# Edge layers of a graph network: 11 of 16 message rows fetched and 5 picked, in place of 12 and 4

### What does this kernel compute?

```python
def _egnn_conv(x, src, dst, edge_attr, W_msg, W_edge, W_root, b):
    msg = x[src] @ W_msg + edge_attr @ W_edge        # 53125 x 96
    agg = jax.ops.segment_max(msg, dst, num_segments=x.shape[0])
    agg = jnp.where(jnp.isneginf(agg), 0.0, agg)
    return agg + x @ W_root + b

c1 = leaky_relu(_egnn_conv(X, src, dst, edge_attr, W1_msg, W1_edge, W1_root, b1))
c2 = leaky_relu(_egnn_conv(c1, src, dst, edge_attr, W2_msg, W2_edge, W2_root, b2))
```

### Which lines change?

The second group of four in every chunk fetches two columns and picks two; the other groups stay at three and one. So a chunk has 11 indirect DMAs in place of 12, and 5 picked columns (250 pick matmuls) in place of 4 (200). DVE's one-hots between the scan steps of the second group are twice as wide. The index tile holds all 16 columns, the broadcast load of source rows is 5 x 128 columns in place of 4 x 128, and the SBUF area lent to the edge layers (saved to DRAM before them and restored after) has 13125 columns in place of 11265; `row_i` moves into unused columns of the weights.

```diff
--- before
+++ after
@@ -28,10 +28,14 @@
 HALF = CH // 2
-FETCHED = Q - 1
-ROWS = NQ * FETCHED
+FETCHES = (3, 2, 3, 3)
+ROWS = sum(FETCHES)
+PICKS = CH - ROWS
+FIRST_ROW = [sum(FETCHES[:q]) for q in range(NQ)]
+FIRST_PICK = [sum(Q - f for f in FETCHES[:q]) for q in range(NQ + 1)]
+PICKED = [q * Q + i for q, f in enumerate(FETCHES) for i in range(f, Q)]
 SCANNED = 2 * CH
-LENT = 11265
+LENT = 13125
 BIG = 3.0e38
@@ -96,10 +100,10 @@
         top = sb("top", [P, NG + 3], F32)
-        idx_ring = sb("idx_ring", [P, 2, ROWS], I32)
+        idx_ring = sb("idx_ring", [P, 2, CH], I32)
         table_scale = weights[:, 11 * D:11 * D + 4]
         bound = weights[:, 11 * D + 4:11 * D + 6]
-        row_i = sb("row_i", [P, J + 1], I32)
+        row_i = weights[:, 11 * D + 6 + J:11 * D + 6 + J + J + 1].bitcast(I32)
         win_i = sb("win_i", [P, WG], I32)
@@ -167,11 +171,11 @@
 
-        pick = lent_columns(NQ * J * P // 2).bitcast(F16).rearrange("p (a j e) -> p a j e", a=NQ, j=J)
+        pick = lent_columns(PICKS * J * P // 2).bitcast(F16).rearrange("p (a j e) -> p a j e", a=PICKS, j=J)
         slot_id = lent_columns(J * P // 2).bitcast(F16).rearrange("p (j e) -> p j e", j=J)
         running = lent_columns(CH * D).rearrange("p (t d) -> p t d", d=D)
-        own_slot = lent_columns(NQ * P).bitcast(F16).rearrange("p (z a e) -> p z a e", z=2, a=NQ)
-        src_row = lent_columns(NQ * P).bitcast(I32)
+        own_slot = lent_columns(PICKS * P).bitcast(F16).rearrange("p (z a e) -> p z a e", z=2, a=PICKS)
+        src_row = lent_columns(PICKS * P).bitcast(I32)
         attr = lent_columns(Q * P)
@@ -358,7 +362,7 @@
 
-                sp.dma_start(src_row, src_t[columns].unsqueeze(0).to_broadcast([P, NQ * P])).then_inc(s_src_row, 16)
+                sp.dma_start(src_row, src_t[columns].unsqueeze(0).to_broadcast([P, PICKS * P])).then_inc(s_src_row, 16)
 
@@ -372,10 +376,10 @@
                         sp.wait_ge(s_pickc, 1)
-                        load_src(slice(0, NQ * P))
+                        load_src(slice(0, PICKS * P))
                         load_attr(slice(0, P))
                         sp.wait_ge(s_own, 1)
-                        load_src(slice(NQ * P, 2 * NQ * P))
+                        load_src(slice(PICKS * P, 2 * PICKS * P))
                 run_t = run_d[n][0:EP, :].rearrange("(p t) d -> p (t d)", t=T)
@@ -387,7 +391,7 @@
                         sp.wait_ge(s_own, it * 2 + (n * NCH + z + 2))
-                        load_src(bass.ds(it * (2 * NQ * P) + (z + 2) * NQ * P, NQ * P))
+                        load_src(bass.ds(it * (2 * PICKS * P) + (z + 2) * PICKS * P, PICKS * P))
                         store(it, z, 0)
@@ -494,9 +498,11 @@
                         pool.sem_inc(s_turn, 1)
-                        for r in range(ROWS):
-                            gather(gathered[:, z, r, :], y_d[n], idx_ring[:, z, r:r + 1]
-                                   ).then_inc(s_gat[z][r // FETCHED], 16)
+                        for q in range(NQ):
+                            for i in range(FETCHES[q]):
+                                t = q * Q + i
+                                gather(gathered[:, z, FIRST_ROW[q] + i, :], y_d[n], idx_ring[:, z, t:t + 1]
+                                       ).then_inc(s_gat[z][q], 16)
 
@@ -669,15 +675,18 @@
                         for q in range(NQ):
-                            pe.wait_ge(s_pick, it * (2 * NQ) + (n * NCH * NQ + z * NQ + q + 1))
-                            for j in range(J):
-                                for k in range(2):
-                                    pe.matmul(bank[q][:, FETCHED * D:Q * D], pick[:, q, j, :], parts[:, j, k, :],
-                                              start=False, stop=False)
-                            pe.wait_ge(s_gat[z][q], it * (16 * FETCHED) + 16 * FETCHED * (n * (NCH // 2) + 1))
+                            f = FETCHES[q]
+                            for i in range(f, Q):
+                                a = FIRST_PICK[q] + i - f
+                                pe.wait_ge(s_pick, it * (2 * PICKS) + ((n * NCH + z) * PICKS + a + 1))
+                                for j in range(J):
+                                    for k in range(2):
+                                        pe.matmul(bank[q][:, i * D:(i + 1) * D], pick[:, a, j, :], parts[:, j, k, :],
+                                                  start=False, stop=False)
+                            pe.wait_ge(s_gat[z][q], it * (16 * f) + 16 * f * (n * (NCH // 2) + 1))
                             for k in range(2):
-                                mm = pe.matmul(bank[q][:, 0:FETCHED * D], ident16,
-                                               gathered[:, z, q * FETCHED:(q + 1) * FETCHED, k * D:(k + 1) * D],
+                                mm = pe.matmul(bank[q][:, 0:f * D], ident16,
+                                               gathered[:, z, FIRST_ROW[q]:FIRST_ROW[q] + f, k * D:(k + 1) * D],
                                                start=False, stop=(k == 1))
@@ -781,16 +790,14 @@
 
-                        act.wait_ge(s_pick, it * (2 * NQ) + NQ * (n * NCH + z + 1))
+                        act.wait_ge(s_pick, it * (2 * PICKS) + PICKS * (n * NCH + z + 1))
                         own(z, it * 32 + 16 * (n * NCH + z + 3))
...
             def index(z, columns):
-                act.activation(idx_ring[:, z, :].rearrange("p (q i) -> p q i", q=NQ),
-                               src_i[:, columns].rearrange("p (q i) -> p q i", i=Q)[:, :, 0:FETCHED],
-                               ACT.Copy).then_inc(s_idx, 1)
+                act.activation(idx_ring[:, z, :], src_i[:, columns], ACT.Copy).then_inc(s_idx, 1)
 
@@ -993,8 +1000,10 @@
                                     dve.wait_ge(s_own, it * 2 + (n * NCH + z + 2))
-                                piece = one_hots(1 - z, q, i * J // Q, (i + 1) * J // Q)
-                                if i == Q - 1:
+                                k = Q - FETCHES[q]
+                                a, part = FIRST_PICK[q] + i * k // Q, i % (Q // k)
+                                piece = one_hots(1 - z, a, part * J * k // Q, (part + 1) * J * k // Q)
+                                if part == Q // k - 1:
                                     piece.then_inc(s_pick, 1)
@@ -1275,8 +1284,8 @@
             dve.wait_ge(s_own, 1)
-            for q in range(NQ):
-                one_hots(0, q, 0, J).then_inc(s_pick, 1)
+            for a in range(PICKS):
+                one_hots(0, a, 0, J).then_inc(s_pick, 1)
 
@@ -1373,7 +1382,7 @@
     src = _np.concatenate([src, src[:, :2 * CH]], axis=1)
-    src_t = src.reshape(P, NCH + 2, NQ, Q)[:, :, :, Q - 1].transpose(1, 2, 0)
+    src_t = src.reshape(P, NCH + 2, CH)[:, :, PICKED].transpose(1, 2, 0)
     ea = ea.reshape(P, NCH, NQ, Q, DE).transpose(1, 2, 4, 3, 0)
```

### What does the profiler show before the change?

The page is one execution under the profiler, slowest core; times in us unless marked ns, Lnnn a source line. Parts: engine busy times, 40 slices in busy tenths (PEclk is TensorE's granted clock), DMA queues, the critical chain, the costliest instruction groups (busy, mean ns, idle before and its releaser), DMA issues.

```text
span 1594.9 us, 43586 instructions
## 1 busy us (share of the span) xinstructions
PE 1155.4 (72%) x17621; PEld 1065.6 (67%) x17621; DVE 1035.0 (65%) x2490; ACT 310.7 (19%) x627; POOL 728.9 (46%) x726
## 2 busy tenths in 40 slices
PE   1056778985877777777656877777777609989998
PEld 0045678964766776766646777776776509989898
DVE  7699973555777777777714677777777765573322
ACT  0599973131000000000022000000000000001111
POOL 4300000004777777777664777777777660000000
PEclk9999997986999999999956899999999958999999
DMA  5300004002444444444422444444444450000000
GB/s 138 82 1 1 1 9 177 8 27 60 120 118 120 119 119 119 119 119 120 116 48 76 119 119 119 120 120 121 118 124 118 121 178 1 1 1 2 1 7 25
DMA packets 60461, 128.97 MB, mean 81 GB/s; under 512 B 17467, under 2 KB 20012, under 8 KB 59372
## 3 DMA queue, kind: packets, MB, share of 16 engines
q1 hardware_dynamic: 36860, 88.57, 17.9%
q0 software_dynamic: 23536, 39.47, 11.5%
HBM read 76.72 MB, written 51.25 MB: 80 GB/s over the span
## 4 chain that ended last, share of the span: by engine, by line
POOL 40%; PE 24%; issue 18%; DVE 6%; ACT 6%; DMA 5%; ACTq 1%; POOLq 0%; DVEq 0%; SPq 0%
POOL HL L440 38%; PE psall L611 16%; PE psall L647 4%; ACT weights L839 4%; DMA HL<-y_d,idx_ring 3%; POOL A L440 2%; PE psall L628 2%; PE psall L542 1%; DVE G L922 1%; ACT A L849 1%; DMA A<-dst_rows,row_i 1%; ACT XT L766 1%; PE psall L553 1%; PE psall L679 0%; DMA HL<-run_d,weights 0%
## 5 line engine op out<-in xcount | busy, mean ns | idle before, releaser
L440 POOL DMA_INDIRECT HL<-y_d,idx_ring x624 | 639.1, 1024 | 243.3 <-issue 183.4
L675 PE MATMUL psall<-G,A 128*128 128x96 f16 x10400 | 521.4, 215 | 0.0
L675 PEld LDWEIGHTS psall<-G,A 128*128 128x128 f16 x10400 | 505.4, 103 | 15.3 <-issue 2.7
L969 DVE TENSOR_TENSOR A<-A 128x768 f16<-128x768 f16 (+1 forms) x836 | 480.3, 575 | 0.0
L988 DVE SCALAR_TENSOR_TENSOR A<-A,reset,psall 128x96 f32<-128x96 f32 x832 | 256.6, 308 | 228.8 <-PE psall L679 228.6
L611 PE MATMUL psall<-HL,A 128*128 128x192 f16 x3125 | 269.5, 250 | 56.1 <-DMA A<-lent_d 39.0
L611 PEld LDWEIGHTS psall<-HL,A 128*128 128x128 f16 x3125 | 267.8, 139 | 57.0 <-DMA A<-lent_d 39.2
L679 PE MATMUL psall<-HL,A 128*128 128x288 f16 x416 | 90.2, 300 | 194.2 <-DMA HL<-y_d,idx_ring 193.1
L679 PEld LDWEIGHTS psall<-HL,A 128*128 128x128 f16 x416 | 25.8, 100 | 216.6 <-DMA HL<-y_d,idx_ring 216.2
L953 DVE TENSOR_REDUCE G<-psall 128x96 f32<-128x192 f32 x125 | 43.4, 356 | 167.8 <-PE psall L611 166.9
L553 PE MATMUL psall<-X 128*128 128x125 f16 x640 | 59.7, 248 | 88.5 <-DVE X L1161 88.5
(11 more groups left out here) (191 smaller groups left out, 815.9 us busy)
## 6 DMA issues: line engine op xcount, KB each, us to landing
run_d<-A SPq DMA_DIRECT2D x104, 384.0 KB
A<-in_src_t SPq DMA_DIRECT2D x54, 256.0 KB
A<-in_edge_attr SPq DMA_DIRECT2D x53, 256.0 KB
HL<-y_d,idx_ring POOLq DMA_INDIRECT x624
lent_d<-A SPq DMA_DIRECT2D x1, 5632.5 KB, 19.8
A<-lent_d SPq DMA_DIRECT2D x5, 1126.5 KB, 5.3
X<-in_x SPq DMA_DIRECT2D x2, 1200.0 KB, 6.2
y_d<-G SPq DMA_DIRECT2D x10, 240.0 KB, 2.0
```

The costliest lines, as they stand in the source:

```text
L440: return pool.indirect_dma_start(out=dest, out_offset=None, in_=table, in_offset=bass.IndirectOffsetOnAxis(ap=index, axis=0))
L675: pe.matmul(bank[q][:, FETCHED * D:Q * D], pick[:, q, j, :], parts[:, j, k, :], start=False, stop=False)
L969: return dve.tensor_tensor(pick[:, a, first:last, :], own_slot[:, z, a, :].unsqueeze(1).to_broadcast([P, last - first, P]), slot_id[:, fir ...
```

### What were the times without the change?

| | before |
|---|---|
| time, median of 3 runs | 1586.79 us (1585.36 to 1591.58) |
| the profiled execution: its own time, its span | 1597.27 us, 1594.9 us |
| PE matmul busy | 1155.4 us (72%) |
| DVE busy | 1035.0 us (65%) |
| POOL busy | 728.9 us (46%) |
| ACT busy | 310.7 us (19%) |
| indirect DMAs of the edge layers, POOL | 624, 639.1 us |
| one-hot and other matmuls of the pick line, PE | 10400, 521.4 us |
| the chain that ended last | POOL 40%, PE 24%, issue 18% |

### Did it help?

New time over old: 1.0463, so slower.

| | before | after |
|---|---|---|
| median time | 1589.18 us (1585.36 to 1593.3, 4 runs) | 1662.97 us (1661.4 to 1663.81, 4 runs) |
| ratio, 95% interval | | 1.0463 (1.0431 to 1.0494) |
| span of the profiled execution | 1594.9 us | 1661.0 us |
| first to last scan step of the edge layers | 384.5 to 1273.3 us | 382.2 to 1339.8 us |
| PE, DVE, POOL busy | 1155.4, 1035.0, 728.9 us | 1269.2, 1115.0, 697.1 us |

The last scan step comes 66.5 us later (1339.8 - 1273.3), and the whole span is 66.1 us longer. From its first to its last scan step, each edge layer took 412.7 and 412.0 us before and takes 449.8 and 445.8 us after, so all of the loss lies in the edge layers. The first row is the second edge layer by busy time, answering to the earlier trace rows (a stretch that begins later, since the layer does), with the same columns.

The account below looks back on a forecast made before the run. The prediction took PE, nearly level with POOL, to bound the edge layers at about 14.8 us per chunk, down from 15.8 us; 1.0 us less over 52 chunks saves 52 us, giving 1536 us, range 1514 to 1562 us.

Parts of the forecast that it names:

- The step that failed: Edge-layer chunk: with gathered rows and banks doubled, the slower engine's mean sets the pace, about 14.8 us, with small gaps.
- The saving on POOL: Edge-layer chunk: one indirect DMA fewer takes POOL from 15.8 us to 11 x 1.32 = 14.5 us.
- The lower end of the range: 1514 us, given as POOL's full saving of 1.3 us per chunk, 68 us.
- The rival: Edge layers: fuller PE gets the low clock longer, 16.9 us per chunk, ending near 1645 us; slower by over 0.5%: 0.06.
- an indirect DMA on POOL: Edge layers: each takes 1.32 us, 1.02 us busy and 0.30 us of issue, with hardly a wait.
- the pace of 14.8 us in my sum: Edge-layer chunk: the pace passes from POOL to PE at about 14.8 us, 1.0 us less than before.
- DVE's 13.2 us per chunk: Edge-layer chunk: 25 more one-hot blocks at 66 ns bring DVE from 11.6 to 13.2 us, staying behind.
- the larger lent area and the moved tiles: Around the edge layers: larger lent area, one more one-hot per layer and wider source load, off path or about 1 us.
- my 14.7 us: Edge-layer chunk: 50 more pick matmuls, 2.5 us, bring PE from 12.2 to 14.7 us at mean granted clock 0.92.

### Why was the prediction wrong?

The change takes one of 12 indirect DMAs out of every chunk of 16 columns and gives PE a fifth picked column, with wider one-hots on DVE between the scan steps of the second group. I predicted 1536 us, since POOL would fall to 14.5 us per chunk and PE would set the pace at 14.8 us; the kernel took 1663 us, 4.6% more than before.

**The main cause: a ring of waits through SP's order, lengthened by the change.** The edge attributes have a single tile. SP loads it for the next chunk only after it has issued the store of the first eight columns' running maximum, and that store waits for the scan of group two. So one turn runs: attribute matmuls, picks of groups one and two on PE (9.6 us up to the end of group two), four scan steps on DVE with one-hots between them (4.0 us), the store's issue (0.5 us), the attribute load (2.9 us), and the next chunk's attribute matmuls. The chain of waits shows one such turn at 17.06 us, against 15.9 us per chunk before. With only the attribute load moved ahead of the stores, the changed kernel took 1558.8 us in place of 1663.0 us, and PE's wait for the attributes, 2.8 us per chunk, was gone. The same move in the kernel before gained nothing (1590.8 us against 1584.2 us): there the ring was shorter than POOL's time.

**Both additions went into the ring.** The second group lies ahead of the store, so its matmuls and its one-hots both lengthen the ring. With the two-pick group last in the chunk and all work the same, the kernel took 1566.5 us. With the second pick left in group two and only its one-hots left out, it took 1553.7 us, and PE's waits for attributes fell from 2.8 to 1.7 us per chunk.

**The step that failed** was that "gathered rows and banks are doubled, so that the slower mean rules and short waits for a landing are absorbed". I compared the engines' totals per chunk, and had checked only what is doubled. The attribute tile isn't, and its reload hangs on a store in SP's order. The trace of before had it. SP's issues there (the store, then the attribute load) and the matmuls that use the load:

```profile
710.38 0.34 SPq L383 DMA_DIRECT2D run_d<-A  x1
711.01 0.34 SPq L357 DMA_DIRECT2D A<-in_edge_attr  x1
...
715.34 1.15 PE L668 MATMUL psall<-weights,A 32*128 32x96 f32 x32
```

The load was issued 4.3 us ahead of its matmuls, and in the trace after it takes 2.8 to 2.9 us from issue to landing. That leaves some 1.4 us of slack, an estimate. Between the attribute matmuls and the end of group two PE also waited for gathered rows, 1.4 us per chunk on average, which it hardly does after the change (0.1 us). The change put 2.1 us of matmuls (the second 50 picks) and 1.3 us of one-hots into the ring: the four scan steps of group two start 0.70 us apart before (723.99 to 726.08 us) and 1.12 us apart after (616.85 to 620.20 us), and the piece behind the fourth isn't waited for. The low clock behind PE's new wait added 1.3 us more.

**The saving on POOL was there, but not reached.** POOL did issue 11 in place of 12, but was idle 2.4 us per chunk waiting for indices that PE's late end releases. Nor did the pace pass to PE: with the ring cut POOL kept it, at 15.3 us per chunk against PE's 13.6 us. That this kernel's 1558.8 us lies in my range of 1514 to 1562 us is luck in part, since the pace came from POOL and not from PE. The lower end of the range was also off from its own account: POOL's full saving of 68 us gives 1519 us and not 1514 us.

**The rival had the right side and the wrong mechanism.** I feared that a fuller PE would be granted the low clock. The granted clock did fall, from 0.92 to 0.90 in the second edge layer, but with PE's waits: behind a 2.93 us wait, the 50 picks took 3.58 us in place of 2.29 us, at 1.2 GHz and not 2.4 GHz for most of that time (a granted clock of 0.62). With the ring cut PE was fuller, 89% busy, and its clock was 0.97. The Trainium skill, TensorE: Matmul & The Clock Gate, section "HAM oscillation — how this bites in real kernels", describes waits for a DMA between groups of matmuls after which each group starts at the low clock; this trace agrees, with 3.58 us behind the wait of 2.93 us, and behind every such wait in 410 to 770 us the picks took 3.1 to 4.2 us. With the wide one-hots left out and shorter waits, it was so in 11 chunks of 24 (2.30 us behind a wait of 1.53 us). The low clock cost 1.3 us of the turn shown, as a part of the ring. Without it the turn would be 15.8 us, an estimate (17.06 - 1.3), no longer than the 15.9 us of before. By this estimate the ring took the gain away, and the low clock in it made up most of the loss; no run shows the ring without the low clock.

**A term that was too low: an indirect DMA on POOL.** I took 1.32 us from start to start as fixed. With the ring cut it was 1.39 us, so 11 took 15.3 us in place of 14.5 us. Against the pace of 14.8 us in my sum that is 0.5 us per chunk, some 26 us in 52 chunks, and that kernel stayed 23 us above my 1536 us. The cause is DVE's extra work: with the ring cut and the wide one-hots left out, POOL's mean went from 1.087 to 1.027 us and the time from 1558.8 to 1525.7 us. The Trainium skill, SBUF — State Buffer, section "Who interferes with whom", says that a `tensor_tensor` with both inputs in SBUF, as the one-hots are, contends with GpSimd's reads, and infers that such an instruction doesn't hold up the making of descriptors. The direction of the first agrees with 0.94 us beside an idle DVE and 1.03 us beside a working one. Whether the reading of the indices or the making of the descriptors was held up, no run here shows, so these numbers don't settle the inference.

**What held.** DVE's 13.2 us per chunk (311.4 us in 259/11 = 23.5 chunks, with the ring cut), and the larger lent area and the moved tiles, which cost nothing that shows: with 12 fetched and 4 picked and these in place the kernel took 1583.9 us against 1584.2 us. PE's own work was 13.6 us per chunk with the ring cut (321.0 us in 23.5 chunks), less than my 14.7 us; its granted clock was 0.97 and not 0.92.

### What carries over to other kernels?

Before you move work onto an engine that has room, follow one turn of every single-buffered tile round the loop, with the order of the queue that loads it; the sum of that ring, not the engines' totals, is the other bound. Look in the trace at how long before its use such a load is issued, less its time to land: that slack, and the waits in that stretch that other work can fill, is what can be added in front of it. A load that stands behind a store in its queue inherits the store's wait. In this kernel, moving work from POOL's DMAs to DVE also slowed the DMAs that stayed, from 1.02 us each to 1.06 us, and to 1.09 us with the ring cut.

### What did the runs show of the hardware that I had not expected?

An indirect DMA occupied POOL for 0.944 us beside an idle DVE, and 1.03 us (before) to 1.10 us (with wide one-hots and the ring cut) beside a working one; beside DVE's scan steps alone it took 0.943 us, as beside an idle one, and beside its one-hots alone 1.14 us (both in the kernel before, 12 each). With the ring cut, leaving out a fifth of DVE's one-hots made the whole kernel 33 us faster, with the same number of DMAs.

PE's low clock came with waits and not with load: at 89% busy the mean granted clock was 0.97, at 83% busy with one wait of 2.8 us per chunk it was 0.90. Behind waits of 2.7 to 3.4 us the next 50 picks took over 3 us in all 21 chunks of a stretch; with waits of 1.4 to 2.5 us they did in 11 of 24 (3.90 us behind a wait of 1.97 us, 2.30 us behind one of 1.53 us).
